# Between the gate and the factorisation loop: inverse input sums straight from PSUM, one step on GpSimd, other banks, another order

### What does this kernel compute?

```python
# x has been through an attention block, a depthwise convolution and a gate
x = sigmoid(logits[:, :, None, None] + x)                 # the gate; x is now 16 x 96 x 16 x 16
x_norm = layernorm_cf(x, g1, b1)                          # over channels, eps 1e-6
x = x + nnmf_conv(jnp.maximum(x_norm, EPS), Wc)           # EPS = 1e-6
y = x.transpose(0, 2, 3, 1)
yn = layernorm_last(y, g2, b2)
out = y + (gelu(yn @ w_fc1 + b_fc1) @ w_fc2 + b_fc2)      # stored as channels first

def nnmf_conv(x, w):                                      # 6 groups, 3 x 3, padding 1
    wp = jnp.abs(w); wp = wp / jnp.maximum(wp.sum(axis=(1, 2, 3), keepdims=True), EPS)
    wt = transpose_kernel(wp, HEADS)
    x = x / jnp.maximum(x.sum(axis=1, keepdims=True), EPS)
    h = 1 / 96 everywhere
    for 25 iterations:
        recon = conv2d(h, wt)
        nu = x / jnp.maximum(recon, EPS)
        h = h * conv2d(nu, wp)
        h = h / jnp.maximum(h.sum(axis=1, keepdims=True), EPS)
    return h
```

### What does the change do?

- `inverse_input_sum` takes the reciprocal of the channel sums directly from PSUM; the clamp at EPS in front of it is gone, and the product of `placed_input` clamps the reciprocal at 1/EPS instead. So that cells outside the image don't hold zero, TensorE first writes ones there (`ones_outside`) in place of zeros; its two matrices are new constants. TensorE's wait for the clamps (`h_s1`) is gone.
- Image 1's add-and-max at the end of `normalised_input` goes from VectorE to GpSimd.
- Image 0 is centred ahead of image 1's gate on TensorE, and copied ahead of image 1's logits on VectorE.
- Image 1's reciprocal goes ahead of image 0's first update on VectorE, and its product behind it.
- Banks: placed inputs in 5 and 7 (5 and 6 before), sums in 6 and 3 (7 and 2 before). Image 1's are prepared later. Products of zeros that only keep TensorE busy (`keep_busy`) write bank 1, and there are eleven where there were five.

```diff
--- before.py
+++ after.py
@@ -140,6 +140,12 @@
     for s in range(SLOTS):
         c[:, C_BACK + s * PCH:C_BACK + s * PCH + PCH] = (slot[:, None] == s) & (half[:, None] * GC + chan[:, None] == np.arange(PCH))
 
+
+    outside = np.ones((SLOTS, OUTER, OUTER), np.float32)
+    for s, (row, col) in enumerate(PIXELS):
+        outside[s, 1 - row:1 - row + BLK, 1 - col:1 - col + BLK] = 0.0
+    c[DIM:DIM + SLOTS, C_RECROW:C_RECROW + 128] = np.arange(SLOTS)[:, None] == slot[None, :]
+    c[DIM:DIM + SLOTS, C_RECCOL:C_RECCOL + OCOL] = outside.reshape(SLOTS, OCOL)
     row = np.arange(HROWS)
     c[:, C_HEADS:C_HEADS + HROWS] = (p[:, None] // WTOK == row[None, :] // HD) | (row[None, :] >= 2 * HD)
     return v, c
@@ -236,7 +242,6 @@
         zq = sb("zq", [DIM, IMGS, PIX])
         zr = sb("zr", [DIM, IMGS, PIX])
         zx = sb("zx", [DIM, IMGS, PIX])
-        s1 = sb("s1", [128, IMGS, OCOL])
         s1r = sb("s1r", [128, IMGS, OCOL])
         r0 = sb("r0", [128, PAIRS, OCOL])
         hf = sb("hf", [128, IMGS, PAIRS, BCOL])
@@ -260,7 +265,7 @@
             b_qk b_kn b_qn b_v b_q b_kh b_kb b_ka b_kp b_va b_s b_mx b_sub b_exp b_pt b_pta b_ptd b_sums b_ln b_rs b_o b_ao b_pb b_pbs b_pr b_h
             c_sq c_var c_ln c_rs c_xn d_f1 d_g d_f2 d_x1 d_clip d_int d_gt d_qn d_hi d_lo diag_made
             f_c f_y f_pool g_mm g_cmb g_log g_lgs f_s
-            h_c h_zc h_sq h_var h_ln h_rs h_g h_xm h_sum h_put h_s1 h_s1r h_nx h_init rec0 r0
+            h_c h_zc h_sq h_var h_ln h_rs h_g h_xm h_xp h_sum h_put h_s1r h_nx h_init rec0 r0
             j_back j_z2 j_c j_sq j_var j_ln j_rs j_yn j_zb k_bias k_bf k_fold k_f1 k_g k_f2 k_out""".split()
         names += [f"{n}{j}" for j in range(IMGS) for n in """rec_four rec_two ln_four ln_two y_four y_two tu_four tu_two
             nu_four nu_two cv_four cv_two hp_four hp_two hsum lns hrec hn_four hn_two""".split()]
@@ -312,7 +317,8 @@
         VAR_A, VAR_C = (6, 7), (0, 2)
         F1, F2 = ((1, 3, 4), (6, 7, 0)), (5, 6)
         TAPS, GATE, BIAS = (5, 4), 7, 5
-        LN1, PUT, PUT_SUM = (3, 4), (5, 6), (7, 2)
+        LN1, PUT, PUT_SUM = (3, 4), (5, 7), (6, 3)
+        IDLE = 1
         SUM = (6, 7)
         BACK, LN2 = (0, 3), (1, 4)
         K1, K2, FILL = ((2, 0, 6), (5, 3, 7)), (1, 4), 2
@@ -378,6 +384,10 @@
                 w_out = band[:, 0, c].rearrange("p n (s o) -> p (n s) o", o=GC)
                 nc.gpsimd.tensor_tensor(w_out, w_out, wrec[:, c * GC:c * GC + GC].unsqueeze(1)
                                         .to_broadcast([128, len(NEAR) * SLOTS, GC]), ALU.mult).then_inc(S["w_norm"], 1)
+
+
+            pool.wait_ge(S["h_g"], IMGS)
+            nc.gpsimd.tensor_scalar(zx[:, 1], zx[:, 1], v(V_B1), EPS, ALU.add, ALU.max).then_inc(S["h_xp"], 1)
 
         @block.scalar
         def _(act):
@@ -769,15 +779,22 @@
             first_reciprocal(2)
             logits(0)
             nc.vector.tensor_scalar(wf1, wf1, v(V_G2), None, ALU.mult).then_inc(S["k_fold"], 1)
+            def centred_copy(j):
+                dve.wait_ge(S["h_c"], j + 1)
+                nc.vector.tensor_copy(zc[:, j], bank[LN1[j]][0:DIM, 0:PIX]).then_inc(S["h_zc"], 1)
+
+            def centred_square(j):
+                dve.wait_ge(S["h_zc"], j + 1)
+                nc.vector.tensor_tensor(zq[:, j], zc[:, j], zc[:, j], ALU.mult).then_inc(S["h_sq"], 1)
+
             extremes(1)
             combined(1)
+            centred_copy(0)
             logits(1)
-
-            for j in range(IMGS):
-                dve.wait_ge(S["h_c"], j + 1)
-                nc.vector.tensor_copy(zc[:, j], bank[LN1[j]][0:DIM, 0:PIX]).then_inc(S["h_zc"], 1)
-                dve.wait_ge(S["h_zc"], j + 1)
-                nc.vector.tensor_tensor(zq[:, j], zc[:, j], zc[:, j], ALU.mult).then_inc(S["h_sq"], 1)
+            centred_square(0)
+
+            centred_copy(1)
+            centred_square(1)
 
 
             def normalised_input(j):
@@ -785,19 +802,21 @@
                 dve.wait_ge(S["h_rs"], j + 1)
                 nc.vector.scalar_tensor_tensor(out=zx[:, j], in0=zc[:, j], scalar=v(V_G1), in1=zr[:, j],
                                                op0=ALU.mult, op1=ALU.mult).then_inc(S["h_g"], 1)
-                dve.wait_ge(S["h_g"], j + 1)
-                nc.vector.tensor_scalar(zx[:, j], zx[:, j], v(V_B1), EPS, ALU.add, ALU.max).then_inc(S["h_xm"], 1)
+                if j == 0:
+                    dve.wait_ge(S["h_g"], 1)
+                    nc.vector.tensor_scalar(zx[:, 0], zx[:, 0], v(V_B1), EPS, ALU.add, ALU.max).then_inc(S["h_xm"], 1)
+
+            def inverse_input_sum(j):
+                dve.wait_ge(S["h_sum"], j + 1)
+                nc.vector.reciprocal(s1r[:, j], bank[PUT_SUM[j]][:, 0:OCOL]).then_inc(S["h_s1r"], 1)
 
             def placed_input(j):
 
-                dve.wait_ge(S["h_sum"], j + 1)
-                nc.vector.tensor_scalar(s1[:, j], bank[PUT_SUM[j]][:, 0:OCOL], EPS, None, ALU.max).then_inc(S["h_s1"], 1)
-                dve.wait_ge(S["h_s1"], j + 1)
-                nc.vector.reciprocal(s1r[:, j], s1[:, j]).then_inc(S["h_s1r"], 1)
                 dve.wait_ge(S["h_s1r"], j + 1)
                 dve.wait_ge(S["h_put"], j + 1)
-                nc.vector.tensor_tensor(nx[:, j], bank[PUT[j]][:, 0:PAIRS * OCOL].rearrange("p (c n) -> p c n", c=PAIRS),
-                                        s1r[:, j].unsqueeze(1).to_broadcast([128, PAIRS, OCOL]), ALU.mult).then_inc(S["h_nx"], 1)
+                nc.vector.scalar_tensor_tensor(out=nx[:, j], in0=s1r[:, j].unsqueeze(1).to_broadcast([128, PAIRS, OCOL]), scalar=INV_EPS,
+                                               in1=bank[PUT[j]][:, 0:PAIRS * OCOL].rearrange("p (c n) -> p c n", c=PAIRS),
+                                               op0=ALU.min, op1=ALU.mult).then_inc(S["h_nx"], 1)
 
             def tagged(j, part):
                 return PARTS[part], ("four", "two")[part] + str(j)
@@ -842,11 +861,13 @@
 
             for j in range(IMGS):
                 normalised_input(j)
+            inverse_input_sum(0)
             placed_input(0)
             first_ratio(0, 0)
             first_ratio(0, 1)
+            inverse_input_sum(1)
+            update(0, 0, 0)
             placed_input(1)
-            update(0, 0, 0)
             update(0, 0, 1)
             first_ratio(1, 1)
             first_ratio(1, 0)
@@ -1121,6 +1142,11 @@
             def cleared(b, n):
                 nc.tensor.matmul(bank[b][:, 0:n], zeros, con[:, 0:n], start=True, stop=True)
 
+            def ones_outside(b):
+
+                nc.tensor.matmul(bank[b][:, 0:OCOL], con[DIM:DIM + SLOTS, C_RECROW:C_RECROW + 128],
+                                 con[DIM:DIM + SLOTS, C_RECCOL:C_RECCOL + OCOL], start=True, stop=True)
+
             def gate(j):
                 pe.wait_ge(S["f_y"], j + 1)
                 pe.wait_ge(S["f_pool"], 2 * (j + 1))
@@ -1155,27 +1181,31 @@
             pe.wait_ge(S["ld_wfc"], 16)
             gate_logits(0)
             pe.wait_ge(S["d_x1"], IMGS)
-            for j in range(IMGS):
-                cleared(PUT[j], PAIRS * OCOL)
-            keep_busy(1, PUT[1], PIX)
+            cleared(PUT[0], PAIRS * OCOL)
+            ones_outside(PUT_SUM[0])
+            pe.wait_ge(S["r0"], PAIRS)
+            keep_busy(1, IDLE)
             pe.wait_ge(S["g_lgs"], 1)
+            centred(0)
             gate(1)
+            keep_busy(2, IDLE)
             gate_logits(1)
-            centred(0)
+            keep_busy(2, IDLE)
+            variance(0)
+            keep_busy(1, IDLE)
+            centred(1)
             pe.wait_ge(S["g_lgs"], IMGS)
-            cleared(PUT_SUM[0], OCOL)
-            centred(1)
-            pe.wait_ge(S["r0"], PAIRS)
-            cleared(PUT_SUM[1], OCOL)
-            variance(0)
-            keep_busy(1, PUT[1], PIX)
+            cleared(PUT[1], PAIRS * OCOL)
+            keep_busy(2, IDLE)
             variance(1)
-            keep_busy(3, PUT[1], PIX)
+            pe.wait_ge(S["h_ln"], 1)
+            ones_outside(PUT_SUM[1])
+            keep_busy(3, IDLE)
 
             def put_sum(j):
 
                 out = bank[PUT_SUM[j]]
-                pe.wait_ge(S["h_xm"], j + 1)
+                pe.wait_ge(S[("h_xm", "h_xp")[j]], 1)
                 for c in range(2):
                     for quarter in range(4):
                         row, col = 1 - quarter % 2, 1 - c
@@ -1200,8 +1230,6 @@
             for j in range(IMGS):
                 put_sum(j)
                 put_input(j)
-
-            pe.wait_ge(S["h_s1"], IMGS)
 
             def correlations_and_sums():
                 correlate(0, 0)
```

### What does the profiler show before the change?

How to read it: one execution, slowest core, us unless ns; L and a number is a source line. 1 busy time by engine, 2 the same in 40 slices (tenths; PEclk the granted TensorE clock), 3 DMA queues, 4 the chain that set the end, 5 groups by cost and what they waited for, 6 DMA issues and landing times.

```text
span 200.2 us, 12941 instructions; the slowest of 8 cores (198.5 to 200.2 us)
## 1 busy us (share of the span) xinstructions
PE 187.6 (94%) x5910; PEld 160.9 (80%) x5910; DVE 145.4 (73%) x612; ACT 100.8 (50%) x360; POOL 11.2 (6%) x23
## 2 busy tenths in 40 slices
PE   8999999898989999999999999999999999999994
PEld 6748579677878888888888889888888898888773
DVE  2699878776867777787777777877777778877421
ACT  2686674351445444445454454455554544554291
POOL 5350700000000000000000000000000000000000
PEclk9999999999999999999999999999999999999999
DMA  3980000000000000000000000000000000000001
GB/s 75 207 241 0 5 0 2 3 0 7 3 3 2 0 0 0 0 0 0 3 0 0 0 0 0 0 2 0 0 0 0 0 2 0 2 0 3 3 0 39
DMA packets 1489, 3.01 MB, mean 15 GB/s; under 512 B 288, under 2 KB 800, under 8 KB 1472
## 3 DMA queue, kind: packets, MB, share of 16 engines
q1 hardware_dynamic: 1360, 2.69, 5.4%
q10 hardware_dynamic: 112, 0.11, 0.2%
HBM read 2.60 MB, written 0.20 MB: 14 GB/s over the span
## 4 chain that ended last, share of the span: by engine, by line
PE 76%; ACT 13%; DVE 8%; issue 3%; DVEq 0%
PE image L1084 25%; PE image L1065 21%; PE sums L1099 8%; ACT ry L500 4%; ACT image L498 4%; PE image L904 3%; DVE hf L840 3%; ACT sums L506 3%; PE image L1114 3%; ACT sums L504 2%; PE image L1258 1%; PE image L950 1%; PE image L1253 1%; PE image L1036 1%; PE image L942 1%
## 5 line engine op out<-in xcount | busy, mean ns | idle before, releaser
L1065 PE MATMUL image<-hf,band 64*64 64x64 f32 x2352 | 60.9, 221 | 6.8 <-DVE hf L840 6.0
L1065 PEld LDWEIGHTS image<-hf,band 64*64 64x64 f32 x2352 | 52.0, 134 | 12.2 <-DVE hf L840 9.3
L1084 PE MATMUL image<-nf,band 64*64 64x64 f32 x2400 | 57.7, 221 | 0.8 <-DVE s L794 0.8
L1084 PEld LDWEIGHTS image<-nf,band 64*64 64x64 f32 x2400 | 52.1, 135 | 2.6 <-DVE s L794 0.9
L498 ACT ACTIVATE image<-image 128x162 f32<-128x162 f32 (+1 forms) x96 | 24.6, 256 | 41.9 <-PE image L1065 39.2
L814 DVE SCALAR_TENSOR_TENSOR rt<-image,ry 128x162 f32<-128x162 f32 (+1 forms) x96 | 26.9, 280 | 19.3 <-ACT ry L500 17.9
L1099 PE MATMUL sums<-hf,con 128*64 128x64 f32 x600 | 31.9, 234 | 0.3 <-DVE hf L833 0.2
L833 DVE SCALAR_TENSOR_TENSOR hf<-image,hf 128x128 f32<-128x128 f32 (+1 forms) x100 | 25.2, 253 | 7.0 <-PE image L1084 5.8
L840 DVE SCALAR_TENSOR_TENSOR hf<-sums,hf 128x128 f32<-128x128 f32 (+1 forms) x100 | 25.2, 253 | 6.2 <-ACT sums L506 5.5
L1099 PEld LDWEIGHTS sums<-hf,con 128*64 128x64 f32 x600 | 23.6, 136 | 5.9 <-DVE hf L833 0.6
L826 DVE SCALAR_TENSOR_TENSOR nf<-rt,ru 128x162 f32<-128x162 f32 (+1 forms) x96 | 26.9, 280 | 1.6
(11 more groups left out here) (185 smaller groups left out, 159.4 us busy)
## 6 DMA issues: line engine op xcount, KB each, us to landing
band<-in_band SPq DMA_DIRECT2D x1, 768.0 KB, 6.9
con<-in_con SPq DMA_DIRECT2D x1, 504.0 KB, 4.5
w<-in_w SPq DMA_DIRECT2D x1, 336.0 KB, 8.5
w<-in_w SPq DMA_DIRECT2D x1, 288.0 KB, 8.8
xw<-in_xw SPq DMA_DIRECT2D x1, 192.0 KB, 3.1
x<-in_x SPq DMA_DIRECT2D x1, 192.0 KB, 8.6
out<-out_t SPq DMA_DIRECT2D x2, 96.0 KB, 1.7
wqkv<-in_wqkv ACTq DMA_DIRECT2D x1, 108.0 KB, 3.3
```

The lines of the kernel that those rows point to most:

```text
L1065: mm = nc.tensor.matmul(outer(out, dy, dx), band[rows, 1, c, n], square(hf[rows, j, c]), start=(n == 0), stop=(n == len(NEAR) - 1), skip_g ...
L1084: mm = nc.tensor.matmul(square(out), band[rows, 0, q, n], outer(nf[rows, j, q], dy, dx), start=(n == 0), stop=(n == len(NEAR) - 1), skip_g ...
```

### How long did it take before?

| what | value |
|---|---|
| time, median of 3 runs | 201.96 us (201.66 to 202.21) |
| the profiled execution: its time, and the span of its slowest core | 202.01 us, 200.2 us |
| spans of the 8 cores | 198.5 to 200.2 us |
| granted TensorE clock | 1.00 (2.4 GHz) from 37 us to the end of the loop |
| TensorE busy | 187.6 us (94%) |
| VectorE busy | 145.4 us (73%) |
| ScalarE busy | 100.8 us (50%) |
| GpSimd busy | 11.2 us (6%), all of it in the first fifth |
| TensorE share of the chain that ended last | 76% |

### What was predicted before the run?

Taken as bound by a chain of short steps through TensorE, ScalarE and VectorE, not throughput: first correlation 0.7 us earlier, about 0.1 lost to image 1's product ahead of the second update, 0.6 off, so 201.3 us, range 200.6 to 201.9.

### Faster or slower?

Change in run time: +0.66%.

| | before | after |
|---|---|---|
| time, median of 19 runs | 201.92 us | 203.25 us |
| ratio, 95% interval | | 1.0066 (1.0056 to 1.0077) |
| span of the slowest core in the profiled execution | 200.2 us | 201.4 us |
| granted TensorE clock, 37 us to the end of the loop | 1.00 | 1.00 |
| start of image 1's readout (t = 0 below), mean of the 8 cores | 36.50 us | 36.70 us |

The kernel became slower by 1.33 us. From there all eight cores agree within 0.01 us, so the stretch can be compared to a hundredth: the loop's first correlation comes 1.12 us later. A pass is the time from ScalarE's logarithm of image 0's sums to the next one in the timeline.

The account below looks back on a forecast made before the run.

Parts of the forecast that it names:

- The front brings image 0's input 0.15 us earlier and image 1's 0.2: Chain ahead of the loop: moving image 0's centring brings the normalised inputs about 0.15 us (image 0) and 0.2 (image 1) earlier.
- the limit of the front: Ahead of image 0's first logarithm: function table loading until 41.14, after image 1's sigmoid; the logarithm waited only 0.16 us for TensorE.
- The fillers only fill waits and bring nothing: TensorE's filler products: they only fill waits, and bring nothing as the clock is at full speed already.
- GpSimd takes about 0.6 us: Image 1's step before its placing: about 0.6 us on GpSimd against 0.35 on VectorE, eating image 1's 0.2.
- the way to the other side: GpSimd wakes late, runs near 1.3 us; fillers delay the gate: placing 1.2 us later, 202.6 us; slower by over 0.3%: 0.11.
- The freed bank and the shorter work on VectorE move the first correlation: End of chain: 0.77 us bank wait freed, 0.35 and 0.23 off VectorE; first correlation near 45.25 instead of 45.99, 0.7 earlier.
- A shift at the first correlation reaches the end almost whole: Loop: untouched and keeping TensorE full, so it passes on a shift almost whole; 0.7 us earlier gives 0.6 off.

### Why was the prediction wrong?

Forecast were 201.3 us, 0.6 us faster; the kernel took 203.25 us instead of 201.92, ratio 1.0066. The main cause is that the images reach the loop later, image 1 most of all: every core starts the loop's first correlation 10.37 us after the readout of image 1's convolution where it was 9.25. These 1.12 us make most of the 1.33. With TensorE's clock held, putting back the order in front of the loop alone made the first correlation 0.89 us earlier, and GpSimd's step alone 0.57 us; with both put back it came 0.34 us earlier than in the kernel before.

**"The front brings image 0's input 0.15 us earlier and image 1's 0.2": wrong in sign, and the largest miss.** I checked for each moved step what it waited for, but not what waited behind it on TensorE. Image 0's centring runs from 38.25 and image 1's gate, whose inputs were ready at 38.37, comes at 38.85 behind it; with that the logits and image 1's sigmoid are 0.39 us later. Image 1's centring then stands behind image 0's variance and a filler: 0.74 us more, 1.13 in all. The table load, which I had rightly read as the limit of the front, ends later too, as it follows that sigmoid; image 0's logarithm starts 0.25 us later instead of 0.15 earlier. Nor did I look at what stands ahead of image 0's placing: its input is ready 0.37 us later than before, and its placing starts 1.03 us later, as it now waits 0.72 us behind the writing of ones and three fillers.

**"The fillers only fill waits and bring nothing": wrong both ways.** They cost time. A filler product uses 32 columns of the array; ahead of one the weight loads stand still for up to 0.36 us and behind one for 0.20, though no other engine is waited for. The Trainium skill, "TensorEngine Tiling (Array Packing)", section "Key Properties", says that changing the tiling mode drains TensorE; the trace's 0.31 to 0.36 us ahead of the fillers agree. With eight fillers left out image 1's sigmoid started 0.19 us earlier on the five cores whose clock was still at full speed. With image 1's centring moved ahead of image 0's variance, its own variance still came 6.09 us after the readout, behind a clearing and two fillers; with both of image 1's products moved and TensorE's work the same, it came at 5.20 instead of 5.93. They also do something: with eight of them left out the granted clock fell to 0.50 for some 10 us and the kernel took 205.35 us. That the clock was at full speed before was no sign that it would stay so. The Trainium skill, "TensorE: Matmul & The Clock Gate", Part 1, lets the clock depend on how busy TensorE has been; the three kernels whose clock fell (205.35 to 205.53 us) are those that lacked the fillers or the second clearing product in front of image 1's gate; with a product of that size put in, the old order kept 1.00. It is not a matter of the program alone, as without that product one core in eight kept 1.00 as well.

**"GpSimd takes about 0.6 us": mis-sized; it measured 1.14.** I took the duration from operations of the same shape that add and multiply. Operations on scratch data measured 1.14 to 1.37 us for add and max, 0.48 to 0.83 for add and multiply. That GpSimd is near 1.3 us stood in the forecast only as the way to the other side, and there as an effect of waking and of VectorE's work. Neither holds: an add and max right behind other work took as long, and one with VectorE busy during 0.04 us of it took 1.14 us too. The Trainium skill, "GPSIMD Engine Reference", section "Engine selection", calls elementwise operations with one input on GpSimd "roughly line-rate" and only those with two about half as fast as on VectorE; here the same add-and-max takes 0.35 us on VectorE, so the measurement differs. With the step back on VectorE the kernel took 202.91 us (1.0054).

**"The freed bank and the shorter work on VectorE move the first correlation": right in mechanism, too large in size.** The 0.77 us wait is gone, and TensorE's placing of image 1 is what binds. But with order and step put back, what is left of the change moved the first correlation by 0.34 us; VectorE's chain for image 0, with image 1's add-and-max ahead of its reciprocal, ends last there.

**"A shift at the first correlation reaches the end almost whole": wrong in the runs that shorten the stretch.** The 22 later passes take 5.69 us in every kernel, but the first two don't. In the kernel before they took 11.89 us together, after the change 11.96, so the delay came through. In the kernels made from it that reach the loop earlier they took 12.30 (VectorE's step back), 12.39 (image 1's products early), 12.59 (old order) and 12.40 (both back); in the one that reached it 0.16 us later, 12.17. TensorE stands still in the middle of its products, 0.19 to 0.74 us at a time, with no other engine to wait for. So the old order alone, 0.89 us earlier at the first correlation, took 203.24 us. What remains of the change, 0.34 us ahead of the kernel before at the first correlation, took 202.69 beside 202.00 (1.0024); its trace, of its fastest execution, shows the 0.34 more than used up in the first two passes. Even without its two costly parts the change was no gain here.

The traces show where these stops lie. Counted from the start of the program in TensorE's own records, products and weight loads, every stop in every kernel lies behind record 1211, 1467 or 1723, always 256 apart, though the six additional fillers move the first correlation from behind record 1059 to behind 1083; on every core they make up what the first two passes take over 2 x 5.69 us, to within 0.2. TensorE's program arrives in blocks: in the 14 us around the entry the trace has four transfers of the instruction queue, 0.07 MB in all, and none between them and the end of the loop. On all cores of all kernels TensorE goes on behind such a place no sooner than 1.2 us after the matching transfer has ended, and where it stopped, 1.2 to 1.6 us after. One core of the kernel before fetched from 52.7 to 54.1 us and stood still until 55.56. So the stops are waits for the next block of program, and time won in front of such a place can be lost at it. The same program shows this too: in the run with the old order whose clock fell, the core that kept it reached the first correlation 9.45 us after the readout and took 12.53 us for the first two passes; the six that came 12.9 to 13.1 us after it took 11.36 to 12.11. Why the stops differ from core to core is open; the transfers take 0.88 to 1.44 us. The Trainium skill, "Runtime: NRT & Kernel Launch", section "Instruction fetch mechanics", says that a taken branch to a target outside the fetched blocks stalls the engine for a fetch. These stops are none of that kind: on that core the loop's first branch came at 56.7 us, behind the stop.

### What carries over to other kernels?

When a step moves ahead of another in an engine's queue, add up what then stands behind it, fillers and their switches of tile shape too. Take the duration of a moved operation from a row with the same arithmetic, not only the same shape: on GpSimd add and max took about twice what add and multiply did (1.14 against 0.60 us). Compare stretches from a common event on all cores, check the granted clock first, and don't count time won ahead of a loop before its first passes have been read.

### What did the runs show of the hardware?

- GpSimd, 96 x 256 fp32, one tensor input: add and max 1.14 to 1.37 us, add and multiply 0.48 (one per-partition operand) and 0.83 (two; 0.60 in the kernel's own seven). VectorE's add and max took 0.35.
- The clock can fall without a long idle stretch: with TensorE busy 1.81 of 2 us and then 1.31 of 2 us it went from 1.00 to 0.50 within the second stretch, and it stayed there for some 10 us, although TensorE was then busy 2.00 of every 2 us. The kernel before, with 2.00 and 1.43, kept it. The program in which it fell kept it on one core of eight.
- TensorE can stop at fixed places of its program for the next block of instructions: behind records 1211, 1467 and 1723 here, for up to 0.74 us, going on 1.2 to 1.6 us after a transfer of the instruction queue has ended. With the clock at full speed this cost 0.5 to 1.2 us over the first two passes (11.87 to 12.59 us against 2 x 5.69), differently from core to core and from kernel to kernel; without the fillers, where the clock had fallen and the first correlation came 12.6 us after the readout, 0.2. Among the kernels made from the changed one it was largest where the loop was reached early, but the kernel before reached it 9.25 us after the readout with 11.89.
